# Self-attention: the next group's turns, latents and token side in the bank of the keys' rotary product

### What does this kernel compute?

```python
# 16 heads, 128 + 64 (rotary) features a head, Q_RANK 192, KV_RANK 64
q_latent, kv_latent = x @ wq_down, x @ wkv_down
q = concat(q_latent @ wq_nope, apply_rope(q_latent @ wq_rope))
k = concat(kv_latent @ wk_nope, apply_rope(kv_latent @ wk_rope))
v = kv_latent @ wv_up
probs = softmax(where(causal, q @ k.T * scale, min))
out = (probs @ v) @ wo
```

### What does the change do?

The turns, the latents and the token side go through `kr_ps` instead of `qa_ps` and `qr_ps`, one after the other at the head of four consecutive steps: the first half of the turned x (lag 2), its second half (lag 3), the latents (lag 4), the token side (lag 5). They stand at the front of TensorE's and ScalarE's lists, and behind the maxima on VectorE. `norm_x` moves from lag 2 to lag 1. They wait until ScalarE has emptied the keys' rotary product of the step before, and the step's own rotary product waits until they have been read. The queries' projection waits for its own banks alone.

```diff
--- before.py
+++ after.py
@@ -1305,7 +1305,7 @@
         G = BATCH // NB
 
 
-        NORM, TURN_X, LATENT, PROJECT = 2, 3, 4, 5
+        NORM, TURN_X, LATENT, TOKEN_SIDE, PROJECT = 1, 2, 4, 5, 5
         SCORES, TURN_P, MIX, OUT, RESIDUAL = PROJECT + 2, PROJECT + 3, PROJECT + 4, PROJECT + 5, PROJECT + 5
         NORM_OUT = RESIDUAL + 2
         BODY = 2 * PAIRS
@@ -1407,32 +1407,39 @@
                 pe.matmul(dst, w_hi, m_lo, start=False, stop=False)
                 return pe.matmul(dst, w_lo, m_hi, start=False, stop=last)
 
-            def turn_x(at, u):
-
-                at.group("xn_ready", u)
-                at.halves("qa_ready", u + TURN_X - PROJECT)
-                at.halves("q_raw_ready", u + TURN_X - PROJECT)
-                for k, dst in enumerate((qa_ps, qr_ps)):
+            def bank_free(at, u, lag):
+
+                at.unit("k_raw_ready", u + lag - 1 - PROJECT)
+
+            def turn_x(k):
+                def stage(at, u):
+                    if k == 0:
+                        at.group("xn_ready", u)
+                    else:
+                        at.wait_part("xt_lo_ready", u, KD, k, PAIRS)
+                    bank_free(at, u, TURN_X + k)
                     for j in range(JT):
-                        mm = pe.transpose(dst[:, j * P:(j + 1) * P], xn[:, j, k * P:(k + 1) * P], ident[:])
-                mm.then_inc(S["tp_ready"], 1)
+                        mm = pe.transpose(kr_ps[:, j * P:(j + 1) * P], xn[:, j, k * P:(k + 1) * P], ident[:])
+                    mm.then_inc(S["tp_ready"], 1)
+                return stage
 
             def latent(at, u):
 
                 i = u // PAIRS % 2
-                at.group("xt_lo_ready", u)
-                at.halves("qa_ready", u + LATENT - PROJECT)
-                at.halves("q_raw_ready", u + LATENT - PROJECT)
+                at.group("xt_lo_ready", u, KD)
+                bank_free(at, u, LATENT)
                 for k in range(KD):
-                    mm = split_mm(qa_ps[:], wkv_hi[:, k, :], wkv_lo[:, k, :], xt_hi[i][:, k, :], xt_lo[i][:, k, :], k == 0, k == KD - 1)
+                    mm = split_mm(kr_ps[:], wkv_hi[:, k, :], wkv_lo[:, k, :], xt_hi[i][:, k, :], xt_lo[i][:, k, :], k == 0, k == KD - 1)
                 mm.then_inc(S["kvt_ps_ready"], 1)
+
             def latent_tokens(at, u):
 
                 i = u // PAIRS % 2
                 at.group("kvt_ready", u, 2)
+                bank_free(at, u, TOKEN_SIDE)
                 hold()
                 for j in range(JT):
-                    mm = pe.transpose(qr_ps[:, j * KV_RANK:(j + 1) * KV_RANK], k_both[i][0][LATENT_ROWS[0], 0, j * P:(j + 1) * P], ident[0:KV_RANK, 0:KV_RANK])
+                    mm = pe.transpose(kr_ps[:, j * KV_RANK:(j + 1) * KV_RANK], k_both[i][0][LATENT_ROWS[0], 0, j * P:(j + 1) * P], ident[0:KV_RANK, 0:KV_RANK])
                 mm.then_inc(S["kvtok_ps_ready"], 1)
 
             def project(at, u):
@@ -1440,20 +1447,23 @@
                 if s == 0:
                     at.group("kvt_lo_ready", u)
 
-                ahead = u + PROJECT - 1
-                if (ahead - TURN_X) % PAIRS == 0 and not at.beyond(ahead - TURN_X):
-                    at.group("xt_lo_ready", ahead - TURN_X)
-                elif (ahead - LATENT) % PAIRS == 0:
-                    at.group("kvtok_ready", ahead - LATENT)
-                else:
-                    at.halves("qa_ready", u - 1)
-                    at.halves("q_raw_ready", u - 1)
+                at.halves("qa_ready", u - 1)
+                at.halves("q_raw_ready", u - 1)
                 for dst, col, done in ((qa_ps, 2 * s * P, "qa_ps_ready"), (qr_ps, (2 * s + 1) * P, "qr_ps_ready")):
                     for k in range(KD):
                         c = slice(col, col + P)
                         mm = split_mm(dst[:], wq_hi[:, k, c], wq_lo[:, k, c], xt_hi[i][:, k, :], xt_lo[i][:, k, :], k == 0, k == KD - 1)
                     mm.then_inc(S[done], 1)
                 at.unit("k_raw_ready", u - 1)
+                now = u + PROJECT
+                for k in range(KD):
+                    turned = now - TURN_X - k
+                    if turned % PAIRS == 0 and not at.beyond(turned):
+                        at.wait_part("xt_lo_ready", turned, KD, k + 1, PAIRS)
+                if (now - LATENT) % PAIRS == 0 and not at.beyond(now - LATENT):
+                    at.group("kvt_ready", now - LATENT, 2)
+                if (now - TOKEN_SIDE) % PAIRS == 0:
+                    at.group("kvtok_ready", now - TOKEN_SIDE)
                 c = slice(s * P, (s + 1) * P)
                 pe.matmul(kr_ps[:], wkr_hi[:, c], kvt_both[i][:], start=True, stop=False)
                 pe.matmul(kr_ps[:], wkr_lo[:, c], kvt_both[i][0:KV_RANK, :], start=False, stop=True).then_inc(S["kr_ps_ready"], 1)
@@ -1519,23 +1529,24 @@
                 if s == PAIRS - 1:
                     mm.then_inc(S["o_ready"], 1)
 
-            steps(pe, [(scores, SCORES, 1), (mix_first, MIX, 1), (project, PROJECT, 1), (mix_rest, MIX, 1), (turn_x, TURN_X, PAIRS), (latent, LATENT, PAIRS),
-                       (turn_p, TURN_P, 1), (out, OUT, 1), (latent_tokens, LATENT, PAIRS)])
+            steps(pe, [(turn_x(0), TURN_X, PAIRS), (turn_x(1), TURN_X + 1, PAIRS), (latent, LATENT, PAIRS), (latent_tokens, TOKEN_SIDE, PAIRS),
+                       (scores, SCORES, 1), (mix_first, MIX, 1), (project, PROJECT, 1), (mix_rest, MIX, 1), (turn_p, TURN_P, 1), (out, OUT, 1)])
 
         @block.scalar
         def _(act):
-            def turn_x(at, u):
-                i = u // PAIRS % 2
-                at.group("tp_ready", u)
-                for k, src in enumerate((qa_ps, qr_ps)):
-                    act.activation(xt_hi[i][:, k, :], src[:], ACT.Copy).then_inc(S["xt_hi_ready"], 1)
+            def turn_x(k):
+                def stage(at, u):
+                    i = u // PAIRS % 2
+                    at.wait_part("tp_ready", u, KD, k + 1, PAIRS)
+                    act.activation(xt_hi[i][:, k, :], kr_ps[:], ACT.Copy).then_inc(S["xt_hi_ready"], 1)
+                return stage
 
             def latent(at, u):
                 i = u // PAIRS % 2
                 at.group("kvt_ps_ready", u)
-                act.activation(kvt_both[i][:], qa_ps[:], ACT.Copy).then_inc(S["kvt_hi_ready"], 1)
+                act.activation(kvt_both[i][:], kr_ps[:], ACT.Copy).then_inc(S["kvt_hi_ready"], 1)
                 for h, r in enumerate(LATENT_ROWS):
-                    act.activation(k_both[i][0][r, h, :], qa_ps[r, :], ACT.Copy).then_inc(S["kvt_ready"], 1)
+                    act.activation(k_both[i][0][r, h, :], kr_ps[r, :], ACT.Copy).then_inc(S["kvt_ready"], 1)
 
             def latent_again(at, u):
 
@@ -1547,7 +1558,7 @@
             def latent_tokens(at, u):
                 i = u // PAIRS % 2
                 at.group("kvtok_ps_ready", u)
-                act.activation(kv_tok[i][:], qr_ps[:, 0:JT * KV_RANK], ACT.Copy).then_inc(S["kvtok_ready"], 1)
+                act.activation(kv_tok[i][:], kr_ps[:, 0:JT * KV_RANK], ACT.Copy).then_inc(S["kvtok_ready"], 1)
 
             def project(at, u):
                 for h, (ps, ready) in enumerate(((qa_ps, "qa_ps_ready"), (qr_ps, "qr_ps_ready"))):
@@ -1592,8 +1603,8 @@
                     last = act.activation(xn1_sb[:, j, :], x1_sb[:, j, :], ACT.Identity, bias=shift1[:, j:j + 1], scale=rstd[:, j:j + 1])
                 last.then_inc(S["xn1_ready"], 1)
 
-            steps(act, [(exps, SCORES, 1), (project, PROJECT, 1), (mix, MIX, 1), (turn_x, TURN_X, PAIRS), (latent, LATENT, PAIRS), (turn_p, TURN_P, 1),
-                        (latent_tokens, LATENT, PAIRS), (latent_again, LATENT + 1, PAIRS),
+            steps(act, [(turn_x(0), TURN_X, PAIRS), (turn_x(1), TURN_X + 1, PAIRS), (latent, LATENT, PAIRS), (latent_tokens, TOKEN_SIDE, PAIRS),
+                        (exps, SCORES, 1), (project, PROJECT, 1), (mix, MIX, 1), (turn_p, TURN_P, 1), (latent_again, LATENT + 1, PAIRS),
                         (norm_x, NORM, PAIRS), (norm_x1, NORM_OUT + 2 + END, PAIRS)])
 
         @block.gpsimd
@@ -1628,12 +1639,12 @@
                 return step
 
 
-            def turn_x(at, u):
-                i = u // PAIRS % 2
-                for k, src in enumerate((qa_ps, qr_ps)):
+            def turn_x(k):
+                def stage(at, u):
+                    i = u // PAIRS % 2
                     at.wait_part("xt_hi_ready", u, KD, k + 1, PAIRS)
-                    last = dve.tensor_tensor(xt_lo[i][:, k, :], src[:], xt_hi[i][:, k, :].bitcast(F32), ALU.subtract)
-                last.then_inc(S["xt_lo_ready"], 1)
+                    dve.tensor_tensor(xt_lo[i][:, k, :], kr_ps[:], xt_hi[i][:, k, :].bitcast(F32), ALU.subtract).then_inc(S["xt_lo_ready"], 1)
+                return stage
 
             def latent(at, u):
                 i = u // PAIRS % 2
@@ -1686,8 +1697,8 @@
                 newton(dve, stepper(at, u, "ln1_step", 2))
```

(4 more changed lines are left out.)

### What did one profiled run look like?

One profiled execution on the slowest core, in us unless ns is written; L12 is line 12 of the kernel. 1 busy time (PEld: TensorE's weight loads), 2 busy tenths in 40 slices (PEclk: granted clock), 3 DMA queues, 4 the chain that ended last, 5 costly groups with the idle time before them and its releaser, 6 DMA issues. The chain is left out here.

```text
span 1945.3 us, 50687 instructions
## 1 busy us (share of the span) xinstructions
PE 1582.4 (81%) x15118; PEld 1253.8 (64%) x15182; DVE 1416.5 (73%) x5230; ACT 1149.4 (59%) x3208; POOL 1114.7 (57%) x1696
## 2 busy tenths in 40 slices
PE   5789889888889858888888888866777489999980
PEld 3567777777777745555555555534655379999980
DVE  3578897887888837777777777747776477777764
ACT  2477777877877626676766677643333245555550
POOL 0366666666665616666666666645666346676660
PEclk9799999999999869999999999977888789999995
DMA  9100101101010010110111001014665657777768
GB/s 248 49 13 12 34 13 42 38 12 35 21 36 23 12 60 18 33 32 23 31 32 32 22 32 32 30 55 154 201 195 185 200 90 117 120 119 117 116 100 349
DMA packets 113055, 149.98 MB, mean 77 GB/s; under 512 B 12796, under 2 KB 99324, under 8 KB 112220
## 3 DMA queue, kind: packets, MB, share of 16 engines
q1 hardware_dynamic: 82204, 99.45, 17.2%
q0 software_dynamic: 28416, 40.46, 11.7%
q10 hardware_dynamic: 2304, 8.39, 1.1%
HBM read 84.14 MB, written 68.30 MB: 78 GB/s over the span
## 5 line engine op out<-in xcount | busy, mean ns | idle before, releaser
L2070 POOL TENSOR_SCALAR_AFFINE_SELECT probs<-probs 128x254 f32<-128x254 f32 (+1 forms) x1024 | 325.7, 355 | 224.7 <-ACT probs L2028 222.4
L2136 DVE CUSTOM_DVE_ANT_0 banded<-s_q,band_sb 128x192 f32<-128x192 f32 x1024 | 304.6, 353 | 116.3 <-PE s_q L1914 116.2
L877 POOL DMA_INDIRECT sum<-ring,pair_at x144 | 224.6, 1560 | 140.9 <-issue 75.0
L2028 ACT ACTIVATE probs<-s_k 128x384 f32<-128x384 f32 x512 | 223.1, 488 | 66.6 <-PE s_k L1919 57.9
L1564 ACT ACTIVATE prob<-s_ps,shift 128x64 f32<-128x64 f32 x512 | 152.8, 324 | 137.2 <-DVE shift L1665 137.2
L1603 POOL TENSOR_TENSOR prob_n<-prob,row_sum 128x512 f32<-128x512 f32 x64 | 67.0, 1046 | 196.5 <-DVE row_sum L1670 196.5
L1914 PE MATMUL s_q<-qk 32*128 32x192 f32 x1024 | 121.0, 313 | 68.3 <-DVE q L2142 49.1
L1914 PEld LDWEIGHTS s_q<-qk 32*128 32x128 f32 x1024 | 78.6, 186 | 137.2 <-DVE row_max L2136 85.7
L2024 ACT ACTIVATE qk<-qk_ps,one_row_sb 128x512 fp32r<-128x512 f32 x128 | 88.0, 688 | 88.9 <-PE qk_ps L1876 88.9
L1659 DVE TENSOR_TENSOR q_both<-q_cos,q_turn 64x512 f32<-64x512 f32 x128 | 130.9, 1023 | 11.5 <-POOL q_turn L1615 5.8
L1610 POOL TENSOR_TENSOR q_cos<-q_raw,cos 128x512 f32<-128x512 f32 x64 | 82.5, 1290 | 82.4 <-ACT q_raw L1555 81.0
(11 more groups left out here) (295 smaller groups left out, 5353.7 us busy)
## 6 DMA issues: line engine op xcount, KB each, us to landing
ring<-pair_rows SPq DMA_DIRECT2D x144, 132.5 KB
x_in<-x SPq DMA_DIRECT2D x16, 512.0 KB, 4.3
half<-sum SPq DMA_DIRECT2D x12, 512.0 KB, 15.7
half<-sum ACTq DMA_DIRECT2D x12, 512.0 KB, 16.2
w_stage<-w_experts SPq DMA_DIRECT2D x16, 352.0 KB, 5.1
x_res<-x SPq DMA_DIRECT2D x8, 512.0 KB, 3.9
x<-x_sb SPq DMA_DIRECT2D x8, 512.0 KB, 3.1
xn<-xn_sb SPq DMA_DIRECT2D x8, 512.0 KB, 2.9
```

Of the source, the lines that this page charges most:

```text
L877: pool.indirect_dma_start(sums[u % SUMS], bass.IndirectOffsetOnAxis(ap=pair_at[:, u % UNITS:u % UNITS + 1], axis=0), y[u % RING], None, co ...
L2028: act.activation(probs[u % 2][:, h, :], st_ps[h % 2][:, 0:2 * WINDOW], ACT.Exp, scale=X_SCALE).then_inc(S["prob_ready"], 1)
L2070: last = pool.affine_select(part, part, [[0, 2], [step, count]], ALU.is_ge, zero, base=least, channel_multiplier=-step)
L2136: last = dve.tensor_tensor_reduce(banded[h % 2][:, c], s_ps[h % 2][:, c], mask_in[:, c], scale=1.0, scalar=MASKED, op0=ALU.add, op1=ALU.ma ...
```

### What were the times without the change?

| | us |
|---|---|
| median of 3 runs | 1949.6 (1944.76 to 1951.57) |
| the profiled execution, its time | 1947.0 |
| its span | 1945.3 |

### What was predicted before the run?

The prediction took TensorE to be busy most of each attention step, ScalarE and VectorE following closely. Its terms, -19.3 + 25.2 + 5.5 + 2, gave +13.4 us, hence 1963 us, range 1942 to 1982.

### Did it help?

Change in run time: +1.6%.

| | before, us | after, us |
|---|---|---|
| median of the runs | 1948.84 (1944.76 to 1951.57, 4 runs) | 1977.36 (1974.46 to 1979.21, 4 runs) |
| ratio | | 1.0158, 95% interval 1.0136 to 1.0181 |
| span of the profiled execution | 1945.3 | 1972.8 |

A forecast was written before the change was run, and what follows sets the result against it.

The forecast's parts named there:

- the direction: Whole kernel: slower at 1963 us expected, chances 0.70 slower, 0.13 the same, 0.17 faster.
- The wait for xn at the head of the step: TensorE before the first turn: stands about 3.6 us for ScalarE's normalised x in seven groups, 25.2 us added.
- The strongest way to the other side: ScalarE less backlogged, xn about 1 us after TensorE's head: added wait 7 us, about 1943 us; chance of faster 0.17.
- The gain of the two waits for the query banks: TensorE before L1417 and L1406: waits of 11.4 and 7.9 us for ScalarE's emptying go, 19.3 us saved.
- the sum: Whole kernel: -19.3 + 25.2 + 5.5 + 2 = +13.4 us, giving 1963 us.
- VectorE's lateness: VectorE in the latents' step: their low part, 0.69 us, now precedes u_lo; 0.7 us in eight groups, 5.5 us added.
- VectorE's long step: Latent products, now ahead of the scores, might push VectorE's long step back: worse than +13.4 us, no size given.
- 2 us for the first group's serial halves: Very first group, with serial halves: may cost 2 us, an estimate.

### Why the direction was right and the size too small

A group of eight units takes eight steps, 0 to 7; the time of a step is counted here from its scores to those of the next. The mix multiplies the turned probabilities and the token side into one PSUM bank, and can't start until VectorE has read the mix before it out of that bank: its output u_lo is the low part of what it read.

The main cause of the 28.5 us: TensorE stands at the head of step 2 of each group until ScalarE has written the normalised x (xn), 23.1 us of waiting in seven groups. With the normalisation moved one step further ahead, and nothing else, the kernel took 1947.46 us instead of 1977.36 us, no difference from before (ratio 0.999, 0.9975 to 1.0004). The second half of the answer is why nothing paid for this wait: what steps 3 and 4 gain, 3.8 us a group (1.2 us of it the turn, moved to steps 1 and 2), is lost again in step 5, 4.1 us a group, where TensorE now waits for VectorE's u_lo and then runs at the lower clock for a while. That u_lo is late because it stands behind the layer norm's inverse square root, a piece of 5.1 us on VectorE. With this piece left out of both kernels, the common bank with xn a step earlier took 1913.44 us and the kernel before 1933.37 us: 19.9 us are won. With the piece in both it was 1.6 us, within the noise.

Point by point:

- *The wait for xn at the head of the step: forecast 25.2 us, 3.6 us in seven groups.* Right in mechanism and nearly in size: seven waits, 23.1 us. With its wake it cost 29.9 us (the run without it). The wake is in part the clock: the turn behind the wait took 1.11 us against 0.60 us for its second half, and the granted clock was 0.69 in the 2.60 us from the next scores on.
- *The strongest way to the other side: xn only 1 us late, 1943 us.* Its terms add up to 1945 us. It did not come; the longest wait was 3.7 us and the mean 3.3 us.
- *The gain of the two waits for the query banks: forecast 19.3 us, kept to the end.* **This is the step that failed.** The waits did go (3.2 us for the common bank came in place), and steps 3 and 4 fell from 22.70 to 18.89 us, 30.5 us in eight groups, of which some 1.2 us a group is the turn, moved to other steps. But the sum took a wait that ends earlier for time that stays won. Before the change u_lo of step 4 ended at 368.12 us and the mix of step 5 started at 368.23 us: VectorE had 0.11 us to spare. After it TensorE got from the scores of step 4 to those of step 5 in 8.64 instead of 11.21 us (1.05 us is the wait that went, 1.46 us the latent products, now ahead of step 4's scores), u_lo came 0.79 us later after the same scores, and the mix waited 3.37 us.
- *VectorE's lateness: forecast 5.5 us, for the latents' low part moved ahead of u_lo.* The same failure, seen from the other engine: mis-sized. That order alone is worth about 5.6 us (1971.76 us with it undone), but step 5 lost 33.1 us in eight groups (8.51 to 12.65 us), of which steps 6, 7 and 0 gave back 10.7 us: 22.4 us. What made it so large is the 5.1 us piece of small layer norm operations that stands ahead of u_lo on VectorE. Without these operations the scores of the last unit came 30.6 us earlier in the changed kernel (norm of x moved ahead), and 11.5 us earlier in the kernel before, where steps 3 and 4 did not move (11.41 and 11.07 us). The piece was in part hidden behind the wait and the latent products that the change took from this place. The prediction had named VectorE's long step as a way to be worse, without giving it a price.
- *The lower clock behind the waits* was not forecast at all, though in size it is the larger part of the loss. From the first scores to the last the same 5932 matmuls kept TensorE busy for 547.05 instead of 529.81 us, 17.2 us more, at a granted clock of 0.94 instead of 0.98; 11.6 us of it lie in step 5. No run takes the clock away without the waits. The waits alone added 11.8 us, close to the 11.4 us that the sum's three terms for them give (-19.3 + 25.2 + 5.5). That is in part luck: the waits before the mix rose from 2.8 to 24.5 us in step 5 and fell from 21.6 to 3.2 us in steps 2, 3, 6 and 7, where the sum had 5.5 us and nothing. An example of the clock, behind the wait for u_lo: after 4.90 us in which TensorE was busy for 1.32 us, the next stretch ran at a granted clock of 0.57, part of it at 1.2 instead of 2.4 GHz, and the two parts of the mix in it lay 6.98 instead of 4.21 us apart. This says the same as the Trainium skill, TensorE: Matmul & The Clock Gate, section "What's actually happening": of the two states, the throttled one is the default, and activity releases it.
- *2 us for the first group's serial halves*, an estimate that no run shows, did not come: the first scores began 1.5 us earlier (82.09 against 83.59 us).

The step times make up the difference: +30.5 (step 1), +6.6 (step 2), -10.9 (step 3), -19.6 (step 4), +33.1 (step 5), -10.7 (steps 6, 7 and 0), together +29.0 us, less the earlier start of 1.5 us: the 27.5 us between the last scores of the two traces.

Still open: what an arrangement with both waits gone and the layer norm intact would take. Spreading the piece over three steps gave 1969.71 us, since it moved the wait from step 5 (12.65 to 7.99 us) to step 7 (8.92 to 12.34 us). No run has the whole piece at a place in which GpSimd is idle.

### What carries over to other kernels?

When an early consumer is moved ahead, look first at where its producer stands in its own engine's list: here a lag of one step between them meant that the end of ScalarE's step and the head of TensorE's next one met, 3.3 us apart. When a wait of the busiest engine is removed, ask how far the next engine was from being late at that place; here u_lo and the mix that needs it lay 0.11 us apart, so TensorE, coming 2.57 us sooner, waited 3.37 us, and the lower clock behind the wait cost nearly as much again, 2.8 us. Price the clock with every new wait: here it made 17.2 us of a loss of 29.0 us between the first and the last scores.

### What did the runs show of the hardware?

Operations of VectorE on 128x4 elements took 0.16 us, or up to 1.2 us when a product of GpSimd on 128x512 elements was running; three in a row each ended 0.02 to 0.03 us after GpSimd's did. After the change this made, in every group but the last, 3.3 us (23.1 us in 21 slow operations) of the 5.1 us piece, and cutting the piece into three in the kernel before raised the slow operations from 21 to 33 (33.2 us). The slow ones include operations with two inputs in SBUF. The Trainium skill, SBUF — State Buffer, section "Who interferes with whom", states that such an operation of VectorE contends with a GpSimd instruction that reads SBUF. The rows agree for these; an operation on integers with a single tensor input (0.89 us) was slow in the same way.
